# Four residual graph layers on eight cores: fp32 projections for the first two pairs of graphs, and another order of loads and splits

## The chip, the cores and the metric

The kernel runs on one Trainium2 chip, as one program on all eight cores. Each core computes 16 of the 128 graphs; the weights are repeated on each, and no core talks to another. The metric is the device time in microseconds of the slowest core.

## The reference, cut to what matters

For 128 graphs of 128 nodes with 256 features there are four layers, each followed by a residual sum and a layer norm:

```python
x = layernorm(x + L0(x, nodemask, adj, adj, W_qkv, W_out, b_out))
x = layernorm(x + L1(x, adj, W))          # relu(cat[x, adj x / degree] W)
x = layernorm(x + L2(x, adj, Wv, ...))    # graph diffusion, three steps
x = layernorm(x + L3(x, adj, W, a))       # graph attention
# L0, for each graph, 8 heads of 64:
q, k, v = split(x @ W_qkv)
attn = softmax(mask(q k^T / 8)) * 0.33 + 0.33 * adj + 0.33 * exp(-adj)
out = (attn v) @ W_out + b_out
```

The change is in L0: in how `x @ W_qkv` is computed for the first four graphs of a core, and in the order of what is around it.

## The kernel before, in words

The program is written out by hand for each engine, with semaphores between them, and each engine takes its steps strictly in the order in which they are written. `program` calls, for each engine, a start (`tensor_start`, `scalar_start`, `vector_start`, `gpsimd_start`) and then 16 slots of layer 0, one for each graph (`tensor`, `scalar`, `vector`, `gpsimd` with g = 0 to 15). The other layers follow in slots of their own.

Layer 0 works on pairs of graphs, m = 0 to 7. The projection of a pair is six pieces: QA, QB, KA, KB (half of the heads of Q or K, for both graphs, 256 columns wide) and V0, V1 (V of one graph, 512 columns). `PIECE_ORDER` is the order of all pieces; two banks of PSUM take them in turn, and ScalarE copies each out (`copy_piece`, line 419) before the bank is used again. The start holds seven pieces, and each slot has up to three (`pieces_beside`).

A piece isn't computed in fp32. x and the weights are both split into an upper and a lower fp16 half, after a division by a scale that comes from the largest magnitude. `split_product` (line 88) adds three products for each of the two blocks of the inner dimension, upper by upper, upper by lower and lower by upper, so that a piece of Q or K is twelve matmuls of 256 columns and one of V six of 512. The scale of a tensor is made in steps on three engines: VectorE reduces to one magnitude for each partition (`magnitude_x` line 511, `magnitude_w` line 605; for V, `sum_v` on ScalarE, line 457), TensorE turns the column into a row (`turn_x`, `turn_w`, by `Spread.turn`, line 147), VectorE takes the largest (line 155) and inverts it, ScalarE writes the upper half (`copy_x_hi` line 404, `copy_w_hi` line 452), VectorE the lower (`copy_x_lo` line 557, `copy_w_lo` line 628). The turns share one half bank; `RUN_ORDER` and `RUNS_BESIDE` number them, and a turn in slot s stands ahead of that slot's output product (`turn_beside`). What is copied out is multiplied by both scales (`scale_back`).

A slot g of layer 0 runs, on TensorE: turn of the weights of graph g in two halves (line 747) with a piece between, score of graph g + 1 (lines 732 and 736), output product of graph g - 1 (line 774), a piece, context of graph g (line 760), a piece. On ScalarE: upper half of x for pair m + 2 in even slots, the copies of the turned weights (line 442) with a piece between, two times four exps of graph g + 1 (line 434), and the rest of the copies. On VectorE: lower half of x, maxima of graph g + 1 (line 562), weighing (lines 569 to 574), residual and statistics. GpSimd makes the gate of the next pair (`make_gate`, lines 344 to 352) from the adjacency and its exponential, adds the bias to x (line 331) and makes the root of the variance. After each slot VectorE takes one entry of the list `preparation` in `program`, which makes the weights of layers 1 to 3 ready.

All loads are issued on SyncE's queue in one order (`sync` of the four layers). The output product waits for `out_loaded`, which counts both b_out and w_out.

```python
PIECES_AT_START = [(0, QA), (0, QB), (0, KA), (0, KB), (1, QA), (1, KA), (0, V0)]
RUN_ORDER = [(X, 0), (W, Q), (W, K), (X, 1), (W, V), (X, 2)]
RUNS_BESIDE = {1: (X, 3), 2: (W1, 0), 3: (X, 4), 5: (X, 5), 7: (X, 6), 8: (W3, 0), 9: (X, 7), 10: (W2A, 0), 11: (W2B, 0)}
```

## Time and profile before

| | |
|---|---|
| time, median of 3 runs | 312.62 us (289.67 to 312.87) |
| profiled execution | 289.36 us |
| span of its cores | 286.2 to 287.6 us |
| mean granted clock of TensorE by core | 0.985 to 0.993 |
| busy: TensorE, VectorE, ScalarE, GpSimd | 91%, 81%, 74%, 50% of the span |
| start of slot 0, 1 and 2 of layer 0 (first turn) | 24.8, 33.3 and 42.4 us |

The profiled execution is of core 2, the slowest. A granted clock of 1.00 is 2.4 GHz, 0.50 is 1.2 GHz. Times in the rows count from the start of the span. The slots of layer 0 last until some 165 us, those of the other layers to the end; the layers overlap by a few slots.

### The profile page before, as it was taken

Reading aid. Unit: us, or ns where it says so; the run is one execution under the profiler, and the core shown is the slowest. Engines: PE = TensorE matmul, PEld = TensorE weight load, DVE = VectorE, ACT = ScalarE, POOL = GpSimd, SP = SyncE. Lnnn points to the kernel's source line nnn. Section 1 sums busy time; section 2 is a strip of 40 time slices with the busy share of each in tenths; the row PEclk is TensorE's granted clock in tenths of the full one; section 3 lists DMA queues with packets and bytes.
Section 4 is the critical chain, followed back from the end, with each engine's and each line's share of the span. In section 5 each row is a group of like instructions: output and inputs, shape, how many; then the busy total and the mean of one; then the engine's idle time right before and its main releaser. Section 6 shows DMA issues by size and latency. Waiting matters only on the chain.

```text
span 287.6 us, 6305 instructions; the slowest of 8 cores (286.2 to 287.6 us)
## 1 busy us (share of the span) xinstructions
PE 261.7 (91%) x1924; PEld 191.8 (67%) x1924; DVE 231.8 (81%) x705; ACT 213.3 (74%) x623; POOL 143.6 (50%) x281
## 2 busy tenths in 40 slices
PE   6797999999999999999999999998999998767860
PEld 6684787777877778787866665555666766545640
DVE  2968879788697998888777669895889997989873
ACT  2586878688786778687798636798788886687864
POOL 1151160541814818145078576458366565276875
PEclk9998999999999999999999999999999999999996
DMA  7898776000000000000043213044121241212413
GB/s 158 224 326 268 187 233 237 0 3 1 3 0 2 0 2 1 3 0 2 0 78 73 39 38 73 19 84 83 36 40 36 40 65 35 49 39 56 127 69 118
DMA packets 31171, 20.48 MB, mean 71 GB/s; under 512 B 26144, under 2 KB 27296, under 8 KB 30752
## 3 DMA queue, kind: packets, MB, share of 16 engines
q1 hardware_dynamic: 31136, 20.06, 27.8%
q8 instruction: 16, 0.26, 0.4%
q14 instruction: 19, 0.16, 0.3%
HBM read 11.67 MB, written 2.10 MB: 48 GB/s over the span
## 4 chain that ended last, share of the span: by engine, by line
issue 35%; POOLq 21%; POOL 16%; PE 15%; DMA 5%; DVE 3%; SPq 2%; ACT 2%; ACTq 0%; DVEq 0%
PE bank L88 9%; DMA a_w_out<-in_w_out 5%; POOLq L882 4%; POOLq L363 4%; POOLq L361 3%; POOL s_x L366 3%; POOL n_y L1476 3%; POOL n_shift L884 3%; POOL a_xb L331 3%; PE bank L1350 2%; PE bank L1356 2%; POOLq L345 2%; POOL a_w_raw L1444 2%; POOLq L877 2%; POOLq L349 2%
## 5 line engine op out<-in xcount | busy, mean ns | idle before, releaser
L434 ACT ACTIVATE bank<-bank,a_negmax 128x128 f32<-128x128 f32 x128 | 44.1, 353 | 12.2 <-DVE a_negmax L562 12.1
L344 POOL TENSOR_TENSOR a_gate<-a_exp_adj,s_adj 128x256 f32<-128x256 f32 x8 | 6.6, 819 | 71.9 <-ACT a_exp_adj L427 71.9
L574 DVE SCALAR_TENSOR_TENSOR a_prob<-bank,a_weight,a_gate 128x128 f32<-128x128 f32 x128 | 36.0, 343 | 1.1
L88 PE MATMUL bank<-a_xt_hi,a_w_hi 128*128 128x256 f16 x128 | 35.3, 276 | 0.0
L88 PE MATMUL bank<-a_xt_lo,a_w_hi 128*128 128x256 f16 x128 | 35.2, 275 | 0.0
L88 PE MATMUL bank<-a_xt_hi,a_w_lo 128*128 128x256 f16 x128 | 35.1, 274 | 0.0
L774 PE MATMUL bank<-a_w_out,a_ctx_t 128*128 128x256 f32 x128 | 30.9, 384 | 0.1
L434 ACT ACTIVATION_READ_ACCUMULATOR bank<-bank,a_negmax 128x1 f32 x128 | 28.1, 219 | 0.0
L562 DVE TENSOR_REDUCE a_negmax<-bank 128x4 f32<-128x512 f32 x32 | 20.6, 684 | 7.8 <-PE bank L736 7.5
L774 PEld LDWEIGHTS bank<-a_w_out,a_ctx_t 128*128 128x128 f32 x128 | 23.5, 193 | 3.4 <-issue 0.3
L890 ACT ACTIVATE s_x<-n_y,n_shift,n_rstd 128x256 f32<-128x256 f32 x41 | 23.9, 591 | 1.1 <-POOL n_shift L884 1.1
L961 DVE TENSOR_TENSOR f_halves<-s_x,f_halves 128x512 f16<-128x512 f32 x24 | 17.8, 746 | 5.1 <-ACT f_halves L954 4.7
L865 DVE BATCH_NORM_STATS2 n_stats<-n_y 128x6 f32<-128x256 f32 x48 | 20.1, 420 | 1.2 <-POOL n_y L1476 0.7
L1629 PE MATMUL bank<-a_xt,d_e_att 128*128 128x256 f32 x32 | 11.1, 429 | 10.2 <-DVE a_xt L1554 7.8
L747 PE MATMUL bank<-s_ident,a_prob 128*128 128x128 f32 x128 | 19.4, 274 | 0.8 <-DVE a_prob L574 0.8
L878 POOL TENSOR_TENSOR n_rstd<-n_veps,s_minus_half 128x2 f32<-128x2 f32 (+1 forms) x25 | 17.8, 712 | 3.7
L442 ACT COPY a_prob_t<-bank 128x512 f32<-128x512 f32 x32 | 18.4, 581 | 1.2 <-PE bank L747 1.2
L1064 ACT ACTIVATE b_xw<-bank,b_w_scale 128x512 f32<-128x512 f32 x16 | 11.0, 689 | 9.9 <-PE bank L88 6.3
L747 PEld LDWEIGHTS bank<-s_ident,a_prob 128*128 128x128 f32 x128 | 15.3, 141 | 4.5 <-DVE a_prob L574 1.3
L736 PEld LDWEIGHTS bank<-a_k_t,a_q_t 64*128 64x128 f32 x256 | 17.8, 197 | 0.5
L419 ACT ACTIVATE a_k_t<-bank,a_back 128x512 f32<-128x512 f32 x16 | 11.1, 694 | 9.4 <-PE bank L88 9.4
L736 PE MATMUL bank<-a_k_t,a_q_t 64*128 64x128 f32 x256 | 17.7, 281 | 0.0
(202 smaller groups left out, 782.0 us busy)
## 6 DMA issues: line engine op xcount, KB each, us to landing
a_xt<-in_xt SPq DMA_DIRECT2D x8, 256.0 KB, 15.2
s_x<-in_x SPq DMA_DIRECT2D x2, 1024.0 KB, 15.0
result<-s_x SPq DMA_DIRECT2D x7, 256.0 KB, 2.2
a_w_raw<-in_w_qkv SPq DMA_DIRECT2D x3, 512.0 KB, 6.6
s_adj_t<-in_adj_t SPq DMA_DIRECT2D x1, 1024.0 KB, 18.8
s_adj<-in_adj SPq DMA_DIRECT2D x1, 896.0 KB, 15.1
a_w_out<-in_w_out SPq DMA_DIRECT2D x1, 512.0 KB, 13.5
b_w_in<-in_w SPq DMA_DIRECT2D x1, 512.0 KB, 15.1
```

The source lines that it names most:

```text
L88: last = nc.tensor.matmul(dst, left[a][kt], right[b][kt], start=i == 0, stop=i == len(passes) - 1)
L434: last = nc.scalar.activation(block, block, ACT.Exp, bias=self.negmax[s][:, c:c + 1], accum_out=self.rowsum[s][:, c:c + 1])
L442: self.nc.scalar.copy(self.prob_t[s][:].rearrange("p c n -> p (c n)"), self.ps_prob_t[s][:]).then_inc(self.turned_sb, 1)
L562: self.nc.vector.tensor_reduce(self.negmax[s][:], self.ps_score[s][:].rearrange("p (c n) -> p c n", c=HEAD_PAIRS), op=ALU.max, axis=AX.X, ...
L574: last = nc.vector.scalar_tensor_tensor(out=self.prob[s][:, c, :], in0=self.ps_score[s][:, c * N:(c + 1) * N], scalar=self.weight[s][:, c: ...
L736: last = nc.tensor.matmul(self.ps_score[s][:, c * N:(c + 1) * N], self.q_t[m % 2][half(s), c, nodes], self.k_t[m % 2][half(s), c, nodes], ...
L747: last = nc.tensor.transpose(self.ps_prob_t[s][:, c * N:(c + 1) * N], self.prob[s][:, c, :], self.sh.ident[:])
L774: last = nc.tensor.matmul(self.ps_out[:, 0:D], self.ctx_t[:, c, :], self.w_out[:, c, :], start=c == 0, stop=c == HEAD_PAIRS - 1)
L865: return chain.mark(self.nc.vector.bn_stats(self.stats[n % self.DEPTH][:], self.y[n % self.DEPTH][:]))
L878: root = nc.gpsimd.tensor_tensor(self.rstd[:, columns], self.veps[:, columns], self.sh.minus_half[:, 0:count], ALU.pow)
L890: self.nc.scalar.activation(self.sh.x[:, n % G, :], self.y[i][:], ACT.Identity, bias=self.shift[:, i:i + 1], scale=self.rstd[:, i:i + 1]). ...
L961: self.nc.vector.tensor_tensor(self.halves[k % 2][:, :, 1, :], nodes, self.halves[k % 2][:, :, 0, :], ALU.subtract).then_inc(self.lo_done, 1)
```

## The change: what it does

- Pairs 0 and 1 are projected in fp32, straight from the buffers in which x and the weights landed (`project_whole`): for a piece of Q or K four fp32 matmuls of 256 columns, for one of V two of 512. Their pieces are copied out with a constant for a scale. The splits of x for these pairs are gone, with their turns.
- Weights are still split, for pair 2 and on, in later places: the first half of Q and of K in the start, their second halves and V's scale in slot 0, V's halves in slot 1.
- Piece (1, KA) moves from the start into slot 0, and the 15 warm-up matmuls of the start stand in a row.
- Q and K are loaded in halves. V comes behind the second x, the first adjacency and the first two mask rows; b_out, w_out and the first half of x come last.
- The gate casts its mask rows ahead of its wait for the exponential, and waits for the tables only before they are used.
- The preparations of later layers are dealt out anew over VectorE's slots: the largest of w1 from slot 0 to 1, the products of layer 2 from 1 and 2 to 3 and 5, those of layer 3 from 5 and 6 to 6 and 7, the largest of wa from 7 to 9.

```diff
-    values = (m, V0 if r == 0 else V1) if g > 0 else None
+    values = (m, V0 if r == 0 else V1) if g > 0 else (1, KA)
-WEIGHT_ORDER = [(Q, A_COLUMNS), (Q, B_COLUMNS), (K, A_COLUMNS), (K, B_COLUMNS), (V, ALL_COLUMNS)]
-PIECES_AT_START = [(0, QA), (0, QB), (0, KA), (0, KB), (1, QA), (1, KA), (0, V0)]
+WEIGHT_ORDER = [(Q, A_COLUMNS), (K, A_COLUMNS), (Q, B_COLUMNS), (K, B_COLUMNS), (V, ALL_COLUMNS)]
+LOADED_PARTS = [(Q, A_COLUMNS), (Q, B_COLUMNS), (K, A_COLUMNS), (K, B_COLUMNS), (V, ALL_COLUMNS)]
+WHOLE = 2
+PIECES_AT_START = [(0, QA), (0, QB), (0, KA), (0, KB), (1, QA), (0, V0)]
-RUN_ORDER = [(X, 0), (W, Q), (W, K), (X, 1), (W, V), (X, 2)]
+RUN_ORDER = [(W, Q), (W, K), (X, 2), (W, V)]
...
     def sync(self, sp):
-        for i in range(3):
-            sp.dma_start(self.w_raw[:, i], d["w_qkv"][:, i]).then_inc(self.w_loaded[i], 16)
-            if i == 0:
+        for i in range(4):
+            part, columns = LOADED_PARTS[i]
+            sp.dma_start(self.w_raw[:, part, :, columns], d["w_qkv"][:, part, :, columns]).then_inc(self.w_loaded[i], 16)
+            if i == 1:
-        sp.dma_start(self.mask_rows_u8[:], d["nodemask"].unsqueeze(0).to_broadcast([N, G, N])).then_inc(self.mask_rows_loaded, 16)
+        sp.dma_start(self.mask_rows_u8[:, 0:2, :], d["nodemask"][0:2, :].unsqueeze(0).to_broadcast([N, 2, N])).then_inc(self.mask_rows_loaded[0], 16)
+        sp.dma_start(self.w_raw[:, V], d["w_qkv"][:, V]).then_inc(self.w_loaded[4], 16)
+        sp.dma_start(self.mask_rows_u8[:, 2:G, :], d["nodemask"][2:G, :].unsqueeze(0).to_broadcast([N, G - 2, N])).then_inc(self.mask_rows_loaded[1], 16)
+        sp.dma_start(self.xt[:, 2], d["xt"][2]).then_inc(self.xt_loaded[2], 16)
+        sp.dma_start(sh.adj[:, 2:4, :], d["adj"][:, 2:4, :]).then_inc(self.adj_loaded[1], 16)
+        sp.dma_start(self.xt[:, 3], d["xt"][3]).then_inc(self.xt_loaded[3], 16)
+        sp.dma_start(self.w_out[:], d["w_out"]).then_inc(self.out_loaded, 16)
-        sp.dma_start(self.w_out[:], d["w_out"]).then_inc(self.out_loaded, 16)
-        sp.dma_start(self.xt[:, 2], d["xt"][2]).then_inc(self.xt_loaded[2], 16)
-        sp.dma_start(self.xt[:, 3], d["xt"][3]).then_inc(self.xt_loaded[3], 16)
...
     def make_gate(self, pool, m):
+        if m < 2:
+            pool.wait_ge(self.mask_rows_loaded[m], 16)
+            pool.drain()
+        nc.gpsimd.tensor_copy(self.mask_rows[:], self.mask_rows_u8[:, 2 * m:2 * m + 2, :])
-        if m == 0:
-            pool.wait_ge(self.mask_rows_loaded, 16)
-            pool.wait_ge(self.tables, 1)
-        nc.gpsimd.tensor_copy(self.mask_rows[:], self.mask_rows_u8[:, 2 * m:2 * m + 2, :])
-        pool.drain()
+        if m == 0:
+            pool.wait_ge(self.tables, 1)
...
-        nc.scalar.mul(dst, src[:], self.back[m % 3][:, part:part + 1]).then_inc(self.proj_sb, 1)
+        if m < WHOLE:
+            nc.scalar.mul(dst, src[:], SCALE if part == Q else 1.0).then_inc(self.proj_sb, 1)
+        else:
+            act.wait_ge(self.back_done, 1 if m == WHOLE and part != V else m)
+            nc.scalar.mul(dst, src[:], self.back[m % 3][:, part:part + 1]).then_inc(self.proj_sb, 1)
     def exp_of_adj(self, act, m):
-        if m < 2:
+        if m < 3:
...
     def sum_v(self, act):
-        act.wait_ge(self.w_loaded[V], 16)
+        act.wait_ge(self.w_loaded[4], 16)
     def scalar_start(self, act):
-        self.copy_x_hi(act, 0)
-        for part, columns in WEIGHT_ORDER[:4]:
-            self.copy_w_hi(act, part, columns)
-        self.copy_piece(act, 0, QA)
-        self.sum_v(act)
+        for c in (QA, QB, KA, KB):
+            self.copy_piece(act, 0, c)
-        self.copy_piece(act, 0, QB)
-        self.copy_piece(act, 0, KA)
-        self.copy_x_hi(act, 1)
-        self.copy_piece(act, 0, KB)
-        self.copy_w_hi(act, *WEIGHT_ORDER[4])
+        self.copy_w_hi(act, *WEIGHT_ORDER[0])
+        self.exp_scores(act, 0, 1)
-        self.exp_scores(act, 0, 1)
-        self.copy_piece(act, 1, KA)
+        self.copy_w_hi(act, *WEIGHT_ORDER[1])
...
+        if g == 0:
+            self.copy_w_hi(act, *WEIGHT_ORDER[2])
+            self.copy_w_hi(act, *WEIGHT_ORDER[3])
+            self.sum_v(act)
+        if g == 1:
+            self.copy_w_hi(act, *WEIGHT_ORDER[4])
...
-    def vector_start(self, dve, chain):
+    def make_tables(self, dve):
-        self.magnitude_x(dve, 0)
-        self.largest_x(dve, 0)
-        self.scale_x(dve, chain, 0)
-        self.magnitude_w(dve, Q)
-        self.copy_x_lo(dve, 0)
-        self.largest_w(dve, Q)
-        self.scale_w(dve, chain, Q)
-        self.scale_back(dve, 0, slice(Q, Q + 1))
-        self.magnitude_w(dve, K)
-        self.copy_w_lo(dve, 0)
-        self.largest_w(dve, K)
-        self.scale_w(dve, chain, K)
-        self.scale_back(dve, 0, slice(K, K + 1))
-        for number in range(1, 4):
-            self.copy_w_lo(dve, number)
-        self.magnitude_x(dve, 1)
-        self.largest_x(dve, 1)
-        self.scale_x(dve, chain, 1)
-        self.copy_x_lo(dve, 1)
-        self.largest_w(dve, V)
-        self.scale_w(dve, chain, V)
-        self.scale_back(dve, 0, slice(V, V + 1))
-        self.scale_back(dve, 1, slice(0, 3))
+    def vector_start(self, dve, chain):
+        for part in (Q, K):
+            self.magnitude_w(dve, part)
+            if part == Q:
+                self.make_tables(dve)
+            self.largest_w(dve, part)
+            self.scale_w(dve, chain, part)
-        self.copy_w_lo(dve, 4)
+        self.copy_w_lo(dve, 0)
+        self.weigh(dve, chain, 0, 1)
-        self.weigh(dve, chain, 0, 1)
-        self.scale_back(dve, 2, slice(0, 3))
+        self.scale_back(dve, 2, slice(0, V))
+        self.copy_w_lo(dve, 1)
...
+        if g == 0:
+            self.copy_w_lo(dve, 2)
+            self.copy_w_lo(dve, 3)
+            self.largest_w(dve, V)
+            self.scale_w(dve, chain, V)
+            self.scale_back(dve, 2, slice(V, 3))
+        if g == 1:
+            self.copy_w_lo(dve, 4)
...
+        if m < WHOLE:
+            self.project_whole(pe, m, c, dst)
+            return
-            pe.wait_ge(self.xt_lo_done, m + 1)
-        if m == 0 and c != V1:
-            pe.wait_ge(self.w_ready, {QA: 1, QB: 2, KA: 3, KB: 4, V0: 5}[c])
+            pe.wait_ge(self.xt_lo_done, m - WHOLE + 1)
+        if m == WHOLE and c != V1:
+            pe.wait_ge(self.w_ready, {QA: 1, KA: 2, QB: 3, KB: 4, V0: 5}[c])
...
+    def project_whole(self, pe, m, c, dst):
+        nc, x = self.nc, self.xt[:, m]
+        if c == QA:
+            pe.wait_ge(self.xt_loaded[m], 16)
+        if m == 0 and c != V1:
+            pe.wait_ge(self.w_loaded[{QA: 0, QB: 1, KA: 2, KB: 3, V0: 4}[c]], 16)
+        if c in (V0, V1):
+            nodes = slice((c - V0) * N, (c - V0 + 1) * N)
+            for kt in range(KT):
+                last = nc.tensor.matmul(dst[:], x[:, kt, nodes], self.w_raw[:, V, kt, :], start=kt == 0, stop=kt == KT - 1)
+        else:
+            part, first = (Q if c in (QA, QB) else K), (0 if c in (QA, KA) else HEAD_PAIRS // 2)
+            for i in range(2):
+                columns = slice((first + i) * 128, (first + i + 1) * 128)
+                for kt in range(KT):
+                    last = nc.tensor.matmul(dst[:, i * 2 * N:(i + 1) * 2 * N], self.w_raw[:, part, kt, columns], x[:, kt, :],
+                                            start=kt == 0, stop=kt == KT - 1)
+        last.then_inc(self.proj_done, 1)
...
     def tensor_start(self, pe):
-        self.warm_up(pe, WARM_UP)
-        self.turn_x(pe, 0)
-        self.warm_up(pe, WARM_UP)
-        self.turn_w(pe, Q)
-        self.warm_up(pe, WARM_UP)
-        self.turn_w(pe, K)
-        self.warm_up(pe, 2)
+        self.warm_up(pe, 3 * WARM_UP)
+        self.turn_w(pe, Q)
-        self.turn_x(pe, 1)
-        self.turn_w(pe, V)
-        self.warm_up(pe, 2)
+        self.turn_w(pe, K)
-        self.project(pe, 1, KA)
-        self.turn_x(pe, 2)
...
+        if g == 0:
+            self.turn_x(pe, 2)
...
+        if g == 0:
+            self.turn_w(pe, V)
...
     def sync(self, sp):
-        sp.dma_start(sh.adj[:, 2:G, :], d["adj"][:, 2:G, :]).then_inc(self.layer0.adj_loaded[1], 16)
+        sp.dma_start(sh.adj[:, 4:G, :], d["adj"][:, 4:G, :]).then_inc(self.layer0.adj_loaded[2], 16)
     def measure_weights(self, dve, chain):
+        pass
+    def take_magnitudes(self, dve):
...
-        sh.spread.weights[W2A] = self.wa, self.w_most, 1
-        sh.spread.weights[W2B] = self.wb, self.w_most, 2
+        sh.spread.weights[W2A] = self.wa, self.w_most, 2
+        sh.spread.weights[W2B] = self.wb, self.w_most, 1
...
     def multiply_weights(self, dve, chain):
+        self.before.take_magnitudes(dve)
+    def make_products(self, dve, chain):
...
     def sum_weights(self, dve, chain):
+        self.before.w.invert(self.nc, chain)
+    def sum_products(self, dve, chain):
     def measure_a(self, dve, chain):
-        self.wa.magnitudes(self.nc).then_inc(self.w_most, 1)
+        pass
...
     def multiply_weights(self, dve, chain):
+        self.before.sum_products(dve, chain)
+    def make_products(self, dve, chain):
     def sum_weights(self, dve, chain):
+        self.make_products(dve, chain)
+    def sum_products(self, dve, chain):
     def measure_weights(self, dve, chain):
+        self.sum_products(dve, chain)
...
     def split_weights(self, dve, chain):
+        self.before.wa.magnitudes(self.nc).then_inc(self.before.w_most, 1)
     def make_penalty(self, pool, first, count):

```

## Rows read from the trace of the kernel before

**Rows 1.** The page: busy time, share of the span and instructions of each engine.

```profile
PE 261.7 (91%) x1924; PEld 191.8 (67%) x1924; DVE 231.8 (81%) x705; ACT 213.3 (74%) x623; POOL 143.6 (50%) x281
```

**Rows 2.** The table by stretch: length, busy time and instructions by engine, PEclk, DMA share, GB/s.

```profile
24.80:33.28 8.48, 7.73 (x67) 6.15 (x67) 6.35 (x21) 5.13 (x21) 0.00 (x0) 0.80 0.81 207
...
33.28:42.40 9.12, 9.12 (x84) 7.22 (x82) 6.92 (x22) 7.11 (x25) 5.54 (x10) 1.00 0.70 213
```

**Rows 3.** Matmuls in order of time, start: start us, us, operation, count, idle before.

```profile
1.69 2.50 PE L780 MATMUL bank<-s_ident 128*128 128x128 f32 x10 [1.69 <-POOL s_ident L319]
...
4.55 2.08 PE L780 MATMUL bank<-s_ident 128*128 128x128 f32 x10
...
7.83 1.28 PE L780 MATMUL bank<-s_ident 128*128 128x128 f32 x10
...
11.17 0.27 PE L88 MATMUL bank<-a_xt_hi,a_w_hi 128*128 128x256 f16 x1
...
17.90 0.39 PE L732 MATMUL bank<-a_minus_big,a_select 64*128 64x512 bf16 x2 [0.24 <-ACT a_k_t L419]
```

**Rows 4.** The same view of TensorE in slot 1.

```profile
36.92 1.89 PE L774 MATMUL bank<-a_w_out,a_ctx_t 128*128 128x256 f32 x8
...
38.65 0.27 PE L88 MATMUL bank<-a_xt_hi,a_w_hi 128*128 128x256 f16 x1
...
39.85 0.27 PE L88 MATMUL bank<-a_xt_hi,a_w_lo 128*128 128x256 f16 x1
```

**Rows 5.** Instructions of ScalarE in order of time, start and slot 0.

```profile
8.89 1.33 ACT L452 ACTIVATE a_w_hi<-a_w_raw,a_w_inverse 128x512 f16<-128x512 f32 x2 [2.67 <-DVE a_w_inverse L621]
...
13.46 1.04 ACT L457 ACTIVATE a_w_hi<-a_w_raw 128x1024 bf16<-128x1024 f32 x1
...
19.94 0.34 ACT L434 ACTIVATE bank<-bank,a_negmax 128x128 f32<-128x128 f32 x1
...
21.33 0.70 ACT L419 ACTIVATE a_q_t<-bank,a_back 128x512 f32<-128x512 f32 x1
...
26.72 0.72 ACT L404 ACTIVATE a_xt_hi<-a_xt,a_x_inverse 128x512 f16<-128x512 f32 x1 [2.14 <-DVE a_x_inverse L546]
...
27.35 1.05 ACT L442 COPY a_prob_t<-bank 128x512 f32<-128x512 f32 x2
```

**Rows 6.** The chain of waits in order of time, its longest piece of DMA.

```profile
7.07 13.46 DMA a_w_out<-in_w_out
```

**Rows 7.** Instructions of GpSimd in order of time, the first gate.

```profile
14.98 0.72 POOL L344 TENSOR_TENSOR a_gate<-a_exp_adj,s_adj 128x256 f32<-128x256 f32 x1 [6.55 <-ACT a_exp_adj L427]
...
17.30 1.43 POOL L352 TENSOR_SCALAR a_gate<-a_gate,a_row_lambda,a_row_uniform 128x128 f32<-128x128 f32 x2 [0.19 <-issue]
```

**Rows 8.** Instructions of VectorE in order of time, slot 0.

```profile
22.88 1.12 DVE L574 SCALAR_TENSOR_TENSOR a_prob<-bank,a_weight,a_gate 128x128 f32<-128x128 f32 x4
...
26.02 0.28 DVE L155 TENSOR_REDUCE a_x_max<-bank 128x1 f32<-128x128 f32 x1
```

**Rows 9.** The same view of VectorE in slots 6, 7 and 9.

```profile
88.94 1.19 DVE L1427 TENSOR_REDUCE d_w_in<-s_prods 128x4 f32<-128x1024 f32 x1
...
99.27 0.73 DVE L106 TENSOR_REDUCE d_w_most<-d_w_in 128x1 f32<-128x512 f32 x2
...
118.71 0.23 DVE L1437 CAST d_ident<-s_ident 128x128 bf16<-128x128 f32 x1
```

**Rows 10.** Matmuls of TensorE in order of time, turns of magnitudes in slots 8 and 10.

```profile
100.45 0.43 PE L147 MATMUL bank<-s_ident,d_w_most 128*128 128x128 f32 x2
...
118.81 0.43 PE L147 MATMUL bank<-s_ident,c_wa_most 128*128 128x128 f32 x2
```

**Rows 11.** The table by stretch, single microseconds of slot 0.

```profile
25.00:26.00 1.00, 0.41 (x4) 0.17 (x2) 1.00 (x4) 0.00 (x0) 0.00 (x0) 1.00 0.83 269
...
27.00:28.00 1.00, 1.00 (x10) 0.91 (x10) 0.52 (x1) 1.00 (x3) 0.00 (x0) 0.50 0.77 170
...
29.00:30.00 1.00, 1.00 (x7) 0.73 (x6) 0.90 (x2) 0.17 (x1) 0.00 (x0) 0.50 0.94 230
```

More of the change, by code:

```diff
@@ L270, in __init__ @@
         self.rdeg_done = sem("rdeg_done")
[L271 to L272 removed]
+        self.w_loaded = [sem(f"w_loaded{i}") for i in range(len(LOADED_PARTS))]
+        self.out_loaded, self.mask_loaded = map(sem, "out_loaded mask_loaded".split())
+        self.mask_rows_loaded = [sem(f"mask_rows_loaded{i}") for i in range(2)]
         self.xt_loaded = [sem(f"xt_loaded{m}") for m in range(PAIRS_OF_GRAPHS)]
[L274 removed]
+        self.adj_loaded = [sem(f"adj_loaded{i}") for i in range(3)]
         (self.mask_made, self.mask_turned, self.tables, self.v_summed, self.w_most_done, self.x_most_done, self.w_scaled, self.w_hi_done, self.w_ready, self.x_scaled, self.back_done,
@@ L603, in magnitude_w @@
     def magnitude_w(self, dve, i):
-        dve.wait_ge(self.w_loaded[i], 16)
+        for half in (2 * i, 2 * i + 1):
+            dve.wait_ge(self.w_loaded[half], 16)
         self.nc.vector.tensor_reduce(self.w_most[:, i:i + 1], self.w_raw[:, i], op=ALU.max, axis=AX.XY,
@@ L965, in turn @@
         if k < self.FIRST:
-            sp.wait_ge(self.layer0.xt_lo_done, k + 1)
+            if k < WHOLE:
+                sp.wait_ge(self.layer0.proj_done, 1 + PIECE_ORDER.index((k, V1)))
+            else:
+                sp.wait_ge(self.layer0.xt_lo_done, k - WHOLE + 1)
         elif k < self.FIRST + self.BUFFERS:
@@ L1038, in split_high @@
     def split_high(self, dve, chain):
-        self.w.invert(self.nc, chain)
+        self.after.make_products(dve, chain)
     def split_low(self, dve, chain):
```

16 lines of the change are left out of this document (6 added, 10 removed).

## The prediction

> **What bounds the kernel now.** I read four views in this order. The page's busy shares come first: TensorE is busy for 91% of the span [rows 1]. A share over the whole span does not say where it is short of work, so the table by stretch comes next. From 33.28 us on, a slot of the first layer (one graph) takes 9.12 us and the matmuls fill all of it, at full granted clock; the slot before it, 24.80 to 33.28, is busy for 7.73 of 8.48 us and runs at a granted clock of 0.80 [rows 2]. A gain ahead of 33.28 us is therefore passed on whole, and later every matmul time added, or wait of TensorE, costs its full length. VectorE is busy for 6.92 us and ScalarE for 7.11 us of such a slot, so both have some 2 us of air [rows 2].
>
> Third, the matmuls in order of time, for the stretch ahead of the slots. The ten warm-up matmuls of the first two batches last to 6.63 us, at some 0.21 us a record; those of the third run at half that. The first projection starts at 11.17 and the first score at 17.90 us [rows 3]. The time between is the splitting of x and of the weights: largest magnitude, scale, upper half on ScalarE, lower half on VectorE, one behind the other. The change removes this from the start. Fourth, the orders of ScalarE and VectorE around slot 0, since that is where the work goes that is moved.
>
> **The price of a piece.** No row shows a projection in fp32, but the output product has its shape: four fp32 matmuls of 256 columns, in eight records, from 36.92 to 38.65 us, 1.73 us. A split piece is twelve records from 38.65 to 39.85 plus one spacing of 0.11, so 1.31 us [rows 4]. Each piece costs TensorE 0.42 us more. For V the two matmuls have 512 columns, for which no row exists: from below the 1.31 us of the split form (nothing lost), from above half as much again as the four 256-column matmuls of the row, 2.6 us, should one long matmul hide less than two short ones. I take 1.73, the same columns in the same type as the row, to which it is nearest. ScalarE copies a piece with a constant scale instead of one per partition; a copy without a scale took 0.52 us in a pair, a scaled step of the same size 0.72 alone [rows 5], and I keep 0.6 to 0.7.
>
> **The start.** The 30 warm-up records run in a row from 1.69 us. 23 of them fit until 6.63 at 0.213 us, the other seven end at 7.4 at full clock or 8.1 at half; I take 7.5. Then QA to 9.2 and QB to 10.9, the two turns, KA to 12.9, KB to 14.6. Is the data there? All 4100 KB up to w_out landed by 20.53 us [rows 6], 200 KB/us. Ahead of and with K's second half stand 1284 KB, so some 6.4 us, 8 with the latency of a transfer; V stands at 2212 KB and 11.1 us, the third x pair at 2692 and 13.5, w_out at 3716 and 18.6, x at 4740 and 23.7. None is late for its reader: w_out is read in slot 1, V from 18.4. Four more issues on SP's queue delay the loads behind them by about 2 us, and nobody waits for those before slot 1. POOL's add_bias moves to 23.7 and stands ahead of a gate that waits for ScalarE until 34 anyway.
>
> ScalarE copies KB by 15.4 us; the score starts at 15.45 against 17.90 [rows 3], a gain of 2.4, and ends at 16.7. ScalarE then has exp of adj and one weight half (0.66, hidden while the score runs), and from 17.35 two groups of four exps, 1.39 us each [rows 5]; VectorE's maxima end at 18.0. The gate has its cast moved ahead: 3.75 us before [rows 7], now 3.2, so from 15.8 to 19.0. VectorE weighs graph 0 at 19.2 + 1.12 [rows 8] = 20.35, second half at 21.9. TensorE starts slot 0 at 20.4, against 24.8: **4.4 us gained**.
>
> **Slot 0.** TensorE alone would take 8.9 us (three pieces in fp32 are 5.2, two turns and a score 2.4, the context 1.1, small turns 0.2), to 29.3. But ScalarE's order is longer. Its first step, the upper half of x for pair 2, needs the scale of that pair: VectorE reads x at 21.9 to 22.5, TensorE turns it behind (1, KA) and the second turn at 23.3, and 0.7 us lies from VectorE's maximum to ScalarE's start, as in before [rows 8, 5]. So ScalarE, whose two turned copies, projection copies and exps stand in order behind it, sits until 24.2. Then: upper half 0.65, copy, piece, copy 1.7, which gives 26.55; the change puts two weight halves, 1.33, and the sum over V, 1.14, ahead of the exps of graph 1: 29.0. Exps of one half 1.4, weighing 0.45 + 1.12: turn (1, 0) at **32.05**, against 33.28. Of the 4.4 us, 1.2 are left, and TensorE is idle from 29.5 to 32.0. What is late next is the sum of V, its turn on TensorE at 29.1 and V's scale at 35.6 us; ScalarE needs that at 35.8, so it costs nothing, with 0.2 to spare.
>
> **Slots 1 to 3.** One piece in each is still fp32 (V1 of pair 0, V0 and V1 of pair 1): 3 x 0.42 = 1.26 us, on the path. V's upper half (two halves' time at most, 1.33 [rows 5]) comes ahead of slot 1's exps, within ScalarE's 2 us of air; V's lower half and the maximum over w1 (1.2 each) come at its end on VectorE, and w1's turn in slot 2 finds it done by 45.5 against 45.7 us. Nothing for these.
>
> **Slots 7 to 10.** The preparations of the later layers move. In slot 7 the reduction over the products of layer 3 (1.19 us) moves in front of the maximum over its weights, which started at 99.27 and took 0.73. TensorE's turn of that maximum was at 100.45; the maximum is now ready only at 99.27 + 1.25 + 0.73 = 101.25: 0.8 us of waiting. In slot 9 the maximum over wa comes behind the lower half and the copy of the identity, 118.9 + 0.73 = 119.65, for a turn that stood at 118.81: 0.85 us [rows 9, 10]. Both waits are on the engine that bounds. The other moved preparations (slots 2, 3, 5, 6) change VectorE's order by 1.2 us at most, within its 2 us of air [rows 2], and I cost them at nothing; if that is gone, 0.2 each.
>
> **The sum** from the profiled execution's own 289.36 us (span 287.6): -1.2 at the start of slot 1, +1.26 for the fp32 pieces, +1.65 for the two waits: +1.7, so **291.0 us**. Between the bounds (warm-up to 8.1 us, V pieces at 1.31 or 2.6, waits of nothing to twice the size) the sum goes from 289 to 293. The median of the runs shown is 312.62; two of the three lie there, and the profiled execution belongs to the third, 289.67. The sum doesn't say in which group a new median falls.
>
> **Rivals.** *The clock falls.* In before, TensorE was busy 0.41 of the microsecond from 25 and between 27 and 30 us ran at a granted clock of 0.50, which is 1.2 GHz: three full rows, 1.5 us lost, 1.6 with the edges [rows 11]. The new kernel avoids that dip, as slot 0 is dense, but has the idle 2.5 us from 29.5; if the clock falls behind it, slot 1 runs part of its matmuls at half speed. It decides from an idle stretch as large as before's 2 to 3 us. Then 291.0 + 1.6 = **292.6 us**, slower than before by 1.1%. For it: the length is about that of before; against it: dense work right ahead. The Trainium skill, "TensorE: Matmul & The Clock Gate", section "HAM oscillation", says that an array left idle is throttled again and meets its next work cold; by that rule, rather than the sum's, 292.6 is the result. The trace agrees, at 0.50 behind the thin stretch.
>
> *ScalarE does not hold slot 0.* If the exps of graph 1 start while TensorE still has work, slot 1 starts at 29.3, not 32.05: 291.0 - 2.75 = **288.2 us**; 286.6 if the waits of slots 8 and 10 are hidden too. For it: in before ScalarE idled 2.14 us ahead of the upper half of x [rows 5], room that the added steps could fill if the scale came earlier. Against it: seven steps stand in one order behind that scale, and in the new order too it comes last.
>
> *The change does not bring the start forward.* If the half transfers land as late as slot 0's need, or the array stays at half clock through the fp32 pieces, the first score is where it was, and the extra 2.5 us on ScalarE and the rest come on top: 291.0 + 2.4, **293.4 us**. Against it: 1284 KB at 200 KB/us.
>
> **How the numbers follow.** My forecast, with its own range of 289 to 292, has 0.45; the falling clock 0.27; ScalarE not holding 0.15; no earlier start 0.05; anything else 0.08. A measurement here can tell about 2%, 5.8 us: 283.6 to 295.1 around 289.36. All four named cases lie inside it. Faster gets 0.05 (all from the last and the lower edge of the third), slower 0.08, no change 0.87. The range starts at 286.5, the lower end of the ScalarE case, and has to reach 312.62 + 3.2 = 316 for a median that falls with the two longer runs; without that it would end at 294.5.
>
> **What would show it.** The first projection near 7.5 us and the first score near 15.5; slot 0 at 20.4; the upper half of x for pair 2 waiting until 24.2; turn (1, 0) at 32; slots 1 to 3 at 9.5 us and the rest at 9.1; TensorE waiting some 0.8 us at the turns of layer 3's and wa's maxima. The prediction is wrong if slot 0 is over at 29 us, if fp32 pieces are longer than 1.8 us, or if the loads of V or w_out are waited for.

## The result: 8.6% slower than before's undisturbed executions

| | before | after |
|---|---|---|
| time, median of the executions | 301.14 us (312.62, 312.87, 289.67, 288.88) | 314.86 us (314.78 to 315.47, four) |
| ratio to before | | 1.086, interval 1.083 to 1.089 |
| profiled execution, span of its slowest core | 289.36, 287.6 us | 314.78, 312.8 us |
| mean granted clock by core | 0.985 to 0.993 | 0.892 to 0.896 |
| start of slots 0, 1, 2 and 14 | 24.81, 33.28, 42.40, 151.78 us | 22.36, 34.09, 45.58, 177.25 us |

Executions with cores at a lower granted clock are left out of the ratio where the same kernel has others, so it compares the 289 us of before with a changed kernel whose executions all had the lower clock; against before's two at 312.6 and 312.9 us it would be 1.007.

The page of the changed kernel: busy time by engine and, in 40 slices, the granted clock. They answer to [rows 1].

```profile
span 312.8 us, 6176 instructions; the slowest of 8 cores (311.7 to 312.8 us)
PE 290.3 (93%) x1874; PEld 209.5 (67%) x1874; DVE 226.8 (72%) x692; ACT 212.8 (68%) x621; POOL 140.4 (45%) x281
...
PEclk9988888888888888888888999999999999999996
```

ScalarE is busy as long as before (212.8 for 213.3 us), VectorE 5 us less. TensorE has 50 instructions fewer and is busy 28.6 us longer. The clock row says why: eights from the third slice to the 22nd. The table by stretch of the same kernel, core 6 (length, busy time and instructions of PE, PEld, DVE, ACT, POOL, granted clock, DMA share, GB/s), answers to [rows 2] and gives the two edges:

```profile
11.00:12.00 1.00, 1.00 (x6) 0.67 (x5) 0.35 (x3) 0.60 (x1) 0.33 (x1) 1.00 1.02 396
12.00:13.00 1.00, 1.00 (x6) 0.85 (x5) 0.90 (x5) 0.00 (x0) 0.00 (x0) 0.84 1.03 357
13.00:14.00 1.00, 1.00 (x6) 0.84 (x5) 0.80 (x1) 0.14 (x1) 0.00 (x0) 0.81 1.47 192
60.00:175.00 115.00, 115.00 (x846) 86.47 (x846) 80.18 (x243) 77.47 (x256) 42.39 (x81) 0.81 0.03 6
...
176.00:177.00 1.00, 1.00 (x7) 0.45 (x6) 0.93 (x3) 0.59 (x1) 0.91 (x2) 1.00 0.00 0
```

In the middle of the fp32 pieces the clock goes from 1.00 to 0.81, a value that stands in none of the rows read before, and it comes back only in slot 13, with slots 14 and 15 of layer 0 still to come and TensorE still busy. All eight cores do the same: they fall between 11 and 13 us and are back between 172 and 176 us. The matmuls in order of time (start, us, operation, count) show the fall inside two equal groups of 16:

```profile
7.73 3.62 PE L746 MATMUL bank<-a_xt,a_w_raw 128*128 128x256 f32 x16
...
11.55 4.37 PE L746 MATMUL bank<-a_xt,a_w_raw 128*128 128x256 f32 x16
```

The loss adds up from slot starts. Slot 2 starts 3.2 us later than before. The twelve slots from there to slot 14 take 131.67 us for 109.38, that is 10.97 for 9.12 each, or 22.3 us more. Together 25.5, and the spans differ by 25.2. From 60 to 175 us TensorE is busy for 115.00 us, so the waits forecast for slots 8 and 10 are gone: at 0.81 the other engines have the air to be in time.

### The profile page after: what moved, and what is told of

Same layout as the page of the kernel before. It is cut to its first block, busy times and chain, and to the rows that moved or that the text cites. A ratio compares the mean times of both kernels' runs of the same rounds, so it can differ in the third digit from the quotient of the medians.

```text
span 312.8 us, 6176 instructions; the slowest of 8 cores (311.7 to 312.8 us)
## 1 busy us (share of the span) xinstructions
PE 290.3 (93%) x1874; PEld 209.5 (67%) x1874; DVE 226.8 (72%) x692; ACT 212.8 (68%) x621; POOL 140.4 (45%) x281
## 4 chain that ended last, share of the span: by engine, by line
issue 41%; POOLq 17%; POOL 14%; PE 14%; DMA 5%; DVE 3%; SPq 3%; ACT 2%; DVEq 0%; ACTq 0%
PE bank L88 9%; DMA s_x<-in_x 5%; POOLq L905 3%; POOLq L371 3%; POOL a_w_raw L1487 3%; POOLq L369 2%; PE bank L1385 2%; POOL n_shift L907 2%; PE bank L1391 2%; POOL a_xb L338 2%; POOLq L353 2%; POOL n_y L1519 2%; POOLq L357 2%; POOL s_x L374 2%; POOLq L373 2%
## 5 line engine op out<-in xcount | busy, mean ns | idle before, releaser
L802 PE MATMUL bank<-a_w_out,a_ctx_t 128*128 128x256 f32 x128 | 35.9, 431 | 0.0
L802 PEld LDWEIGHTS bank<-a_w_out,a_ctx_t 128*128 128x128 f32 x128 | 26.6, 218 | 4.6 <-issue 0.2
L88 PE MATMUL bank<-a_xt_lo,a_w_hi 128*128 128x256 f16 x96 | 29.4, 306 | 0.0
L88 PE MATMUL bank<-a_xt_hi,a_w_hi 128*128 128x256 f16 x96 | 29.3, 305 | 0.0
L88 PE MATMUL bank<-a_xt_hi,a_w_lo 128*128 128x256 f16 x96 | 29.2, 305 | 0.0
L775 PE MATMUL bank<-s_ident,a_prob 128*128 128x128 f32 x128 | 22.1, 302 | 1.0 <-DVE a_prob L584 0.8
L775 PEld LDWEIGHTS bank<-s_ident,a_prob 128*128 128x128 f32 x128 | 17.6, 155 | 7.8 <-issue 4.3
L764 PEld LDWEIGHTS bank<-a_k_t,a_q_t 64*128 64x128 f32 x256 | 19.8, 218 | 0.6
L788 PE MATMUL bank<-a_prob_t,a_v 128*64 128x128 f32 x256 | 20.0, 306 | 0.0
L788 PEld LDWEIGHTS bank<-a_prob_t,a_v 128*64 128x64 f32 x256 | 15.7, 152 | 4.8 <-issue 4.8
```

The source lines that it names most:

```text
L88: last = nc.tensor.matmul(dst, left[a][kt], right[b][kt], start=i == 0, stop=i == len(passes) - 1)
L764: last = nc.tensor.matmul(self.ps_score[s][:, c * N:(c + 1) * N], self.q_t[m % 2][half(s), c, nodes], self.k_t[m % 2][half(s), c, nodes], ...
L775: last = nc.tensor.transpose(self.ps_prob_t[s][:, c * N:(c + 1) * N], self.prob[s][:, c, :], self.sh.ident[:])
L788: last = nc.tensor.matmul(self.ps_ctx[64 * s:64 * s + 64, c * N:(c + 1) * N], self.v[m % 2][:, gg, first:first + DH], self.prob_t[s][:, c, ...
L802: last = nc.tensor.matmul(self.ps_out[:, 0:D], self.ctx_t[:, c, :], self.w_out[:, c, :], start=c == 0, stop=c == HEAD_PAIRS - 1)
```

## The experiments

"After" is the changed kernel, "before" the one before it. The two questions were what the change does at full clock, and what brings 0.81. Every later group of runs had executions of before beside it on its chip, seven chips in all; the record doesn't number the chip of the first measurement. Below, a core has fallen in an execution when its granted clock, as the mean of the span, is 0.95 or less; the other cores lie at 0.97 or more. In 7 of the 101 executions of before two or four cores had fallen. Shorter stretches at 0.81 hardly move that mean and show only in a profile.

**The fp32 pieces alone**, on the kernel before (splits still made, start in the old order):

```diff
+        if m < 2:
+            self.project_whole(pe, m, c, dst)
+            return
```

> The kernel before with one thing of the change: pairs 0 and 1 are projected in fp32 from the landed buffers; splits, order, transfers and warm-up stay as before (the splits of these pairs are still made and not used). Three theories on the granted clock of 0.81 that the changed kernel has from 12.8 to 175 us. Fp32 theory: the fp32 projections bring it, so all runs of this kernel have it, near 313 to 318 us. Density theory: the unbroken busy stretch of TensorE from 1.7 us on brings it; this kernel keeps the two gaps of over 1 us in its start, so its runs are spread as those of before, 289 + 12 x 0.42 = 294 us or some 316. Chance theory: any kernel falls in some of its executions, the changed one too; mixed here as well.

294.62 us (four executions), ratio 1.015 (1.009 to 1.021). Twelve pieces by 0.42 us give 5.0 us; the three executions without fallen cores lie 4.1 us above before's (294.14 for 290.04). In the fourth cores 0 to 3 fell to a mean of 0.88 (322.43 us), as in 2 of before's 13 beside it. So on this chip the fp32 pieces by themselves don't make 314.86. They do come with 0.81 for a while: in the profiled execution, of 294.14 us, all eight cores fell at 25 us, around the seventh fp32 piece, cores 0 to 3 for 4 us and cores 4 to 7 for 15 us. Core 1 and then core 4 by stretch:

```profile
26.00:27.00 1.00, 0.90 (x8) 0.51 (x8) 0.86 (x5) 0.32 (x2) 0.00 (x0) 0.81 0.88 161
30.00:31.00 1.00, 1.00 (x13) 0.67 (x13) 0.58 (x3) 1.00 (x8) 0.00 (x0) 1.00 0.63 186
```

```profile
26.00:27.00 1.00, 1.00 (x5) 0.43 (x4) 0.93 (x4) 0.21 (x1) 0.00 (x0) 0.81 1.05 368
38.00:39.00 1.00, 1.00 (x6) 0.57 (x4) 0.00 (x0) 0.21 (x1) 0.85 (x2) 0.81 0.65 221
41.00:42.00 1.00, 1.00 (x6) 0.89 (x5) 1.00 (x2) 0.54 (x3) 0.55 (x1) 1.00 0.96 301
```

Cores 0 to 3 of this execution end at 288.9 to 290.2 us, cores 4 to 7 at 291.0 to 292.4.

**A dense start alone**, on the kernel before: its later warm-ups doubled (`WARM_UP = 10`, the first batch left at 5), so that TensorE is loaded through the splitting.

> The kernel before with the two gaps of TensorE in its start filled: 10 warm-up matmuls ahead of the turn for Q and 10 ahead of that for K, in place of 5; no fp32 projection. Density theory: TensorE is busy without a gap of note from 1.7 to 17 us, so all runs fall to a granted clock of 0.81 and take some 313 us. Fp32 theory: as before, runs at 289 us and runs at 313 us. Chance theory: the same.

289.69 us (ten), 0.998 (0.995 to 1.0005), no core fell, and in the profile no core is at 0.81 in its start or slots. So a start kept busy with the identity didn't bring it on this chip.

**Fewer warm-ups, or a pause ahead of K's pieces**, on after:

```diff
-        self.warm_up(pe, 3 * WARM_UP)
+        self.warm_up(pe, WARM_UP)
...
+        pe.wait_ge(self.w_scaled, 1)
         self.project(pe, 0, KA)
```

> The changed kernel with 5 warm-up matmuls in place of 15, so TensorE idles from 4 us until the first half of Q has landed at some 5.5 us and starts its projections at 1.2 GHz. Density theory: the clock stays at 1.00, or falls in some runs only; then the time shows what the rest of the change is worth: 312.8 us less 19% of the 162 us at 0.81 is 282 us, and by my prediction's sum 291. Fp32 theory: all runs at 0.81, some 314 us.

> The changed kernel with one more wait: TensorE begins the first half of K (line 820) only when the scale of Q is there, so it idles some 1 us at 11.5 us, as before did twice in its start. Density theory: with the gap ahead of the point where the clock fell (12.8 us), some or all runs stay at 1.00 and take 283 to 292 us. Fp32 theory: all runs fall, some 315 us.

293.52 us (1.012; 1.008 to 1.017) and 295.12 us (1.018; 1.013 to 1.023), no core fell, and neither profile has 0.81. The pause was there, the figure in the bracket of this matmul row of the second:

```profile
12.67 3.72 PE L746 MATMUL bank<-a_xt,a_w_raw 128*128 128x256 f32 x16 [0.93 <-DVE a_w_inverse L632]
```

It looked as if either edit kept the clock up. They had no control, which the next run gave, on another chip.

**After, unchanged**

> The changed kernel itself, on the chip of these runs: if the start of the changed kernel is the cause, TensorE's granted clock falls to 0.81 at 12 to 13 us on all cores in every run, some 315 us. If the fall belongs to the chip or to chance, some runs stay near 293 us, the time of the changed kernel with 5 warm-up matmuls.

293.27 us (293.12 to 293.47, four), 1.012 (1.008 to 1.016), no core fell. Four executions at 314.8 us in the first measurement, four at 293.3 on this chip: the same program. The two edits above had therefore shown nothing about 0.81, and this run is what the prediction had been about. The matmuls of core 5 in order of time, with the idle time before in brackets:

```profile
7.09 3.62 PE L746 MATMUL bank<-a_xt,a_w_raw 128*128 128x256 f32 x16
...
15.32 0.39 PE L760 MATMUL bank<-a_minus_big,a_select 64*128 64x512 bf16 x2 [0.58 <-ACT a_k_t L427]
...
18.36 1.88 PE L740 MATMUL bank<-a_w_raw,a_xt 128*128 128x512 f32 x4
...
20.79 0.63 PE L775 MATMUL bank<-s_ident,a_prob 128*128 128x128 f32 x4 [0.55 <-DVE a_prob L584]
...
29.61 0.27 PE L147 MATMUL bank<-s_ident,a_w_most 128*128 128x128 f32 x1
31.96 0.33 PE L775 MATMUL bank<-s_ident,a_prob 128*128 128x128 f32 x1 [2.08 <-DVE a_prob L584]
```

and ScalarE of the same core, whose wait ahead of the upper half of x holds what stands behind it:

```profile
24.44 0.72 ACT L412 ACTIVATE a_xt_hi<-a_xt,a_x_inverse 128x512 f16<-128x512 f32 x1 [2.53 <-DVE a_x_inverse L556]
...
28.77 0.34 ACT L445 ACTIVATE bank<-bank,a_negmax 128x128 f32<-128x128 f32 x1
```

The start gives 4.0 us (20.79 for 24.81), and ScalarE's late exps take most of it back: slot 1 starts at 31.96, 1.32 us ahead of before. Behind the 2.08 us of idleness the clock falls to half, as in before's slot 0 [rows 11], where it did so on cores 2 and 4 and on no other. The table by stretch of this core:

```profile
30.00:31.00 1.00, 0.00 (x0) 0.00 (x0) 0.62 (x3) 1.00 (x7) 0.00 (x0) 1.00 0.84 267
...
33.00:34.00 1.00, 1.00 (x3) 0.42 (x2) 1.00 (x4) 0.91 (x3) 0.49 (x1) 0.56 0.87 164
34.00:35.00 1.00, 1.00 (x2) 0.23 (x1) 1.00 (x2) 0.00 (x0) 0.86 (x2) 0.50 0.76 117
35.00:36.00 1.00, 1.00 (x5) 0.66 (x3) 0.90 (x6) 0.55 (x1) 0.82 (x2) 0.50 0.86 210
36.00:37.00 1.00, 1.00 (x12) 0.74 (x12) 0.10 (x1) 0.74 (x3) 1.00 (x3) 0.73 1.10 216
...
31.96:43.20 11.24, 11.23 (x79) 8.01 (x80) 8.59 (x29) 8.23 (x26) 6.12 (x10) 0.85 0.97 268
```

Slot 1 takes 11.24 us for 9.12: 0.42 for its fp32 piece, 1.7 for the clock. It is not so on every core. All eight idle for 2.07 to 2.09 us ahead of slot 1; cores 0 to 3 and 5 fall to half, cores 4, 6 and 7 stay at 1.00, and slot 1 of core 4 takes 9.59 us (32.40 to 41.99). The slowest core is one that fell. Slots 2 and 3 take 0.70 and 0.44 more, and the waits view (waited for: total, times, longest) has both forecast waits:

```profile
PE bank L147 <- DVE d_w_most L106: 1.2, 1, 1.2
...
PE bank L147 <- DVE c_wa_most L106: 0.4, 1, 0.4
```

-1.32 + 2.12 + 0.70 + 0.44 + 1.24 + 0.45 = +3.6 us; the spans differ by 3.7 (291.3 for 287.6).

**The same on four chips.** To see how often 0.81 comes, after ran again, with other kernels, on three further chips.

> The changed kernel once more, in a call of its own with the one below. The granted clock of 0.81 came in four executions of four in the first measurement, and in none of four in the second (293.3 us). Theory that the change brings the fall: it falls in clearly more executions than the kernel before beside it. Theory that it belongs to the chip and to chance: both fall equally seldom or equally often.

> The changed kernel again, to count on what share of its executions, and on which cores, the granted clock falls to 0.81. So far: four of four on all cores, none of four, one of six on one die. If the change brings it: clearly more than in the kernel before beside it. If it is chip and chance: none or few, 293.2 us otherwise.

> The changed kernel on one more chip. Chip and chance theory: 293.2 us at full clock, and if this chip lets the clock fall at all, then in the kernel before too. Theory that the change brings it: falls here and not in the kernel before beside it.

293.13 us (six; one of them 314.19, with cores 4 to 7 at 0.89), 1.011; 293.24 (six), 1.012; 293.42 (seven), 1.009 (1.005 to 1.012). With the first of these four chips, 1 of 23 executions had fallen cores, about as often as before's. (In the profile of the last chip cores 4 and 5 are at 0.81 for some 3 us, from 21 us on.) At full clock the change costs 0.9 to 1.2% on each chip, less than the 2% that a measurement was taken to tell, but with every interval above 1. In the four profiles 16 of 32 cores had the half clock behind slot 0 (5, 2, 5 and 4 of eight), so the slowest of eight has it nearly always. The idleness was as long on all 32, 2.07 to 2.10 us; what differs is when it ended. The 14 cores whose slot 1 began by 32.12 us all fell to half. Of the 18 that began it from 32.21 us on, two did, the two that had been at 0.81 shortly before. So it is the cores in the lead that are held back, and in the profile above they end only 0.2 to 1.2 us behind those that stayed up (290.4 to 291.3 for 290.1 to 290.2 us). Why the time decides, no run here shows.

**The data of the fp32 matmuls, and more of them.** The first replaces the operands of pair 0's Q and K matmuls by the identity (that part of the result is left out). The other two repeat the matmuls of pair 0 twice more, with the real data and with the identity.

> The changed kernel with the same instructions, but the 16 fp32 matmuls of pair 0's Q and K multiply the identity by the identity instead of weights by x (so Q and K of the first pair are not computed, and its scores are of other numbers). Theory of operands: it is dense fp32 work on real numbers, not a busy TensorE as such, that brings the clock to 0.81, so here it stays at 1.00 and the time is 292 to 295 us. Theory of the unbroken stretch: busy is busy, so it falls as in the changed kernel, 315 us.

> The changed kernel with each fp32 matmul of pair 0's Q and K done three times over (same operands, same result): 32 more matmuls, an unbroken fp32 stretch of 21 us from 7.7 us on in place of 7 us. At full clock it costs 13.8 us, 307 us. Theory that dense fp32 work on real numbers, started on all cores together, brings 0.81: the fall comes in most executions, 325 to 335 us. Theory of chip and chance: as in the changed kernel, few.

> As p1_longer_fp32, but the 32 added matmuls multiply the identity by the identity. At full clock 307 us. Theory of the operands: the fall is rarer than in p1_longer_fp32. Theory that a busy TensorE is enough: the same share as there.

292.9 us (1.0105); 310.08 us (1.0705; 1.067 to 1.074) and 308.43 us (1.064; 1.061 to 1.067), no core at 0.81 through the layer in any. The 32 added matmuls are 13.8 us long and cost 16.8 and 15.2 us over after on the same chip. In the profiles the two forms differ in the clock. With the real data all eight cores fall to 0.81 between 15 and 17 us, cores 4 to 7 for 5 us and cores 0 to 3 for 15 us; with the identity no core does. The same stretch on core 0 of each, the real data first:

```profile
16.00:31.00 15.00, 14.92 (x58) 12.06 (x56) 2.09 (x8) 1.37 (x3) 0.00 (x0) 0.81 0.98 303
```

```profile
16.00:31.00 15.00, 14.42 (x80) 12.18 (x80) 2.70 (x11) 2.71 (x5) 0.87 (x2) 1.00 0.98 259
```

The means agree in the other executions: in each of the five with real data at least two cores lie at 0.977 or below, in the four with the identity no core lies below 0.984. So on this chip more fp32 matmuls on real numbers bring 0.81 for a while, where as many on the identity don't. The fall through the layer, 325 to 335 us, came with neither. The first of the three forms tells nothing, as after didn't fall on its chip either.

**The scale of x for pair 2 earlier**, with five warm-ups: its magnitude ahead of graph 0's maxima, its turn ahead of piece (1, QA). The second run also puts the preparations of the later layers back into before's order.

```diff
+        self.magnitude_x(dve, 2)
         self.maximum(dve, 0, 0)
...
+        self.turn_x(pe, 2)
         self.project(pe, 1, QA)
         self.project(pe, 0, V0)
```

> The changed kernel with 5 warm-up matmuls (293.5 us) and the scale of x of pair 2 made in the start: its magnitude ahead of the maxima of graph 0, its turn right behind the score. Theory that ScalarE's order behind the late scale is what holds slot 0: the upper half of x starts with slot 0, turn (1, 0) comes 2 to 3 us earlier, the fall to 1.2 GHz behind the idle stretch goes or shrinks, 289.5 to 291 us. If ScalarE's other added steps hold it, the time stays at 293 us.

> The same as c3_early_x_scale, and the products of layers 2 and 3 and the largest of wa back in the slots of VectorE that they had before or one beside. If TensorE's waits at the turns of layer 3's and wa's magnitudes in slots 8 and 10 cost what I forecast (0.8 and 0.85 us), it is 1.2 to 1.7 us below c3_early_x_scale, some 288.5 us; if they are hidden, equal to it.

293.32 us (ten, 1.010; 1.007 to 1.0135) and 291.54 us (ten, 1.005; 1.001 to 1.009). Three executions of the first had the four cores of one die at a mean of 0.82 to 0.95. The scale came too early; the waits view of the first, core 1:

```profile
PE bank L147 <- DVE a_x_most L521: 2.9, 1, 2.9
```

VectorE on the same core had waited for the load of x itself:

```profile
17.46 0.69 DVE L521 TENSOR_REDUCE a_x_most<-a_xt 128x1 f32<-128x512 f32 x1 [3.23 <-DMA a_xt<-in_xt]
```

Everything of slot 0 stood behind that turn, and behind the wait this core ran at the half clock from 18 to 24 us. The old preparations alone are worth 1.6 us (293.13 and 291.54 us without the executions with fallen cores); the waits of slots 8 and 10 are gone.

**The scale behind the maxima**: magnitude behind `copy_w_lo(0)`, largest and scale between the two weighings, the turn behind (0, V0); old preparations; 15 warm-ups.

> The changed kernel (15 warm-up matmuls) with the scale of x of pair 2 made a little earlier only: its magnitude behind the maxima of graph 0 and the first lower half, its turn behind piece (0, V0), its largest between the two weighings, so that nobody waits for the landing of that x as in c3_early_x_scale; and the preparations in their old slots. Theory of the late scale: ScalarE's upper half of x starts near 21.7 us in place of 24.4, turn (1, 0) near 29.7 in place of 32.0, no idle stretch of 2 us and no fall to 1.2 GHz behind it, waits at the turns in slots 8 and 10 gone: 293.3 - 2.3 - 1.6 - 1.7 = 287.7 us, below the kernel before. If other steps of ScalarE hold slot 0, it stays near 291.5 us.

289.69 us (twelve, one of them 298.64 with cores 4 to 7 at a mean of 0.95), 0.998 (0.996 to 1.0006). In core 4 the upper half of x starts at 21.63 instead of 24.44 us and slot 1 at 29.61 instead of 31.96, with no idleness ahead of it:

```profile
21.63 0.77 ACT L412 ACTIVATE a_xt_hi<-a_xt,a_x_inverse 128x512 f16<-128x512 f32 x1
...
29.61 0.65 PE L775 MATMUL bank<-s_ident,a_prob 128*128 128x128 f32 x4
```

But cores 0 and 1, and only these, were at 0.81 for 14 us and ended 3.5 and 2.9 us behind core 4. Four other executions, of 290.06 to 290.71 us, have two or four cores with the same mean of 0.98 and spans of 287 to 289 us; the six that are left take 288.4 to 289.3. Spans by core of the profiled one, then core 0 by stretch:

```profile
core 0: 288.9 us, clock 0.982
core 1: 288.3 us, clock 0.980
core 2: 285.1 us, clock 0.993
...
core 4: 285.4 us, clock 0.994
```

```profile
21.00:22.00 1.00, 0.43 (x3) 0.15 (x2) 0.96 (x5) 1.00 (x4) 0.00 (x0) 0.88 1.05 326
...
25.00:30.00 5.00, 5.00 (x44) 3.93 (x42) 3.38 (x7) 5.00 (x18) 0.54 (x1) 0.81 1.03 343
...
36.00:37.00 1.00, 1.00 (x18) 0.93 (x14) 0.00 (x0) 1.00 (x2) 1.00 (x3) 0.92 0.93 174
```

**Each half of that alone**, on after: the old preparations; and the scale behind the maxima.

> The changed kernel with the preparations of layers 2 and 3 back in their old slots (or one beside), nothing else. The prediction puts 0.8 and 0.85 us of waiting of TensorE on the moved ones, at the turns in slots 8 and 10; the changed kernel at full clock showed 1.24 and 0.45 us. If these waits cost their full length: 293.3 - 1.7 = 291.6 us. If they are made up for later: 293.3 us.

> The changed kernel with the scale of x of pair 2 made behind the maxima of graph 0 and turned behind piece (0, V0), nothing else. Theory of the late scale: turn (1, 0) near 29.6 us in place of 32.0, no fall to 1.2 GHz behind it: 293.3 - 2.3 - 1.6 = 289.4 us. If the gain is lost again by slot 3, it is at 291 us or more.

Here it was as in the first measurement. Medians 314.81 us (five) and 314.15 us (six), and every one of the eleven executions had fallen cores, so there is no ratio at full clock. (In one of the second form cores 4 to 7 had 0.81 as the mean of the whole span, and took 327 to 329 us.) Seven executions of before beside them: 289.83 us, one at 311.82. The spans of the second's profile:

```profile
core 3: 311.5 us, clock 0.896
core 4: 287.6 us, clock 0.991
core 5: 288.1 us, clock 0.992
core 6: 310.7 us, clock 0.895
core 7: 310.4 us, clock 0.894
```

Cores 4 and 5 stayed at full clock beside 6 and 7. The same stretch on core 4 and on core 6:

```profile
60.00:175.00 115.00, 112.70 (x935) 85.15 (x933) 93.83 (x275) 86.11 (x272) 54.54 (x92) 1.00 0.09 18
```

```profile
60.00:175.00 115.00, 115.00 (x845) 86.19 (x845) 81.91 (x249) 77.73 (x255) 42.54 (x80) 0.82 0.03 6
```

Cores fell in pairs (0-1, 2-3, 4-5, 6-7): 32 of 44 pairs in these eleven executions, 1 of 28 in before's seven, on one chip. In both profiles it begins at 11 to 13 us, in pair 0's fp32 pieces and ahead of all that either edit moves. So on this chip the new start, which both forms share with after, does bring the fall; after itself wasn't run on it. The cores that stayed up time the halves: 288.2 to 289.4 us with the old preparations and 287.2 to 288.3 with the scale, against 290.1 to 291.3 in the profile of after at full clock. That is 1.9 and 3 us, for 1.7 and 3.9 forecast.

**Both halves and five warm-ups**: the scale behind the maxima, the old preparations, `warm_up(pe, WARM_UP)`.

> The version with the scale of x behind the maxima and the preparations in their old slots, with 5 warm-up matmuls in place of 15. On a chip that lets the clock fall it shows whether the shorter busy start falls less often than h1_after_fifth; otherwise both forms of this version take the same, 288.4 to 290 us, as e3_after_warm5 and the changed kernel did.

> The version of h2_scale_warm5 once more, on whatever chip comes. If it is one like that of k1_old_preps_only, where forms of the changed kernel fell to 0.81 on pairs of cores in all executions, it shows whether the shorter start (5 warm-up matmuls, then an idle stretch until the first weights land) keeps the clock at 1.00 where 15 in a row did not: theory of the unbroken start, 288.8 us; theory that the fp32 projections themselves are enough, 312 us or more. On any other chip: 288.8 us again.

288.83 us (nine), 0.993 (0.990 to 0.996), and on another chip 288.59 us (twelve), 0.996 (0.994 to 0.998). None of the twelve had fallen cores there, before had in 3 of 17, and neither profile shows 0.81. It is the one version that beats both kernels, though before by 0.4 to 0.7% only. Neither chip was one on which after is known to fall, so whether it stays up there wasn't tried.

## Why the prediction was wrong

**The start: right.** First projection 7.1 to 7.7 us (7.5), an fp32 piece 1.72 (1.73), also for V with its 512 columns, first score 15.32 (15.45), slot 0 at 20.79 (20.4), no load waited for by slot 0.

**Slot 0: right.** ScalarE waits to 24.44 (24.2), exps from 28.77 (29.0), turn (1, 0) at 31.96 (32.05).

**Slots 1 to 3 and the two waits: right in size.** 0.42 to 0.44 a slot, w1's turn 0.2 us late where nothing was forecast; waits of 1.24 and 0.45 us (0.8 and 0.85), 1.69 in sum (1.65).

**The clock behind the idle stretch: missed in the forecast, right as a rival.** The likeliest case left it out because slot 0 is dense; it came all the same, on half of the cores, and the time is that of the slowest. It gave 1.7 us (1.6), and the rival's 292.6 us stands against 293.1 to 293.4. That is near in part by luck: the cores that fell had been in the lead, so the kernel lost some 1.1 us by it in the profile shown (291.3 for 290.2). The step behind the 0.27 was to read the clock from one core: before's own trace has the half clock in slot 0 on two cores of eight, its slowest among them, and on three others at 9 to 12 us, which says that it comes on some cores only and that eight of them try.

**The step that failed: every length was taken from rows at a granted clock of 1.00, and the clock was held to be no matter of the change.** Two of the three times shown of before lay 23 us above its profile. The prediction widened its range to 316 for them, without which it would end at 294.5, so that 314.9 lies inside only by this; and it said that the sum doesn't tell in which group a median falls, but made no case of it: the whole 8.6% had no rival, and "no change" got 0.87. Its price stood in the times, 312.6 us. What could not be read off any row is how the change moves its chance, from 2 of 4 executions to 4 of 4 in the first measurement, from 1 of 7 to 11 of 11 for two near forms on one chip, and not to be seen on four others.

On this the trace and a page can be put side by side. The granted clock fell to 0.81 at 11 to 13 us on all cores in the first measurement and stayed there until 172 to 176 us. The Trainium skill, "TensorE: Matmul & The Clock Gate", section "Seeing it yourself", has a peak-current limiter that takes a whole die to 13/16 of full clock once three of its cores run dense matmuls. The level agrees, 0.81. The condition doesn't: before's TensorE works without a pause from 60 to 140 us on all eight cores, at 1.00 in its profile, and cores fell in 7 of its 101 executions only. Nor does the die: cores 4 and 5 stood at 0.99 beside 6 and 7 at 0.895. By the page's rule, as an estimate from the times above, both kernels would have been at 313 to 315 us, and the change worth less than 1%.

**What is shown, and what stays open.** That the new start can bring the fall through layer 0 is shown on one chip (32 of 44 pairs of cores against 1 of 28, side by side). That fp32 matmuls on real numbers can bring 0.81 for 4 to 15 us is shown as well: all eight cores had it with more of them and none with as many on the identity, and in one profile all eight had it with the pieces alone on before, while the profile of before with twice the warm-ups has none. In after it begins some 4 us behind the first of them. That the long fall has the same cause is an inference from this. What makes it last 160 us in one measurement, some microseconds in another, and not come at all in most, is open; so is whether that goes by the chip or by the moment, as each chip was measured once. A part of the warm-ups isn't ruled out either: forms with five of them fell in 3 of 45 executions, but none was run where the long fall was common. That it is a limit on current is the page's account; no run here measures it.

## What to carry to other kernels

A sum of instruction lengths holds for one granted clock. Where executions of the kernel before stand 8% apart, read the clock by core first, and by microsecond on every core, since a mean of 0.98 can hide 14 us at 0.81. Make the lower one a case with its own price and chance, and time the change on several chips with the old kernel beside it before any edit is credited with a cure. In a start of engines that work in strict order, look for the value that comes last at the head of the longest queue: a scale moved 2.8 us earlier was worth 3 us, while put in front of slot 0 it made TensorE wait 2.9. A preparation that is moved has a reader; the row of that reader's turn prices the move: 1.65 us forecast, 1.69 measured.

## What the runs showed of the hardware

- TensorE's clock has a third level, 0.81. It comes by pairs of cores or on all of them. In the profiles it lasted 3 to 5 us (cores 4 and 5 of after on one chip, cores 4 to 7 with the longer fp32 stretch), 14 or 15 us, or 160 us (after); in two executions it is the mean of the whole span on four cores (327 to 329 us).
- At 0.81 a slot takes 10.97 us instead of 9.12. That is 1.20 times and not 1/0.81, 1.23.
- Real operands matter: 32 more fp32 matmuls on x and the weights brought 0.81 on eight cores of eight, 32 on the identity on none.
- How often the fall lasts through the layer changed with the measurement for one and the same program: 4 of 4 executions in the first, 1 of 23 on four chips later.
- At 0.81 the 1.7 us of waits in slots 8 and 10 are gone, as the other engines don't slow down with TensorE: an exp of ScalarE takes 351 ns in the mean and 353 in before, a matmul of the output product 431 and 384.
- The same 2.08 us without a matmul, behind 22 us of nearly unbroken work, were followed by 0.50 for some 3 us on 16 of 32 cores (1.7 us lost) and by nothing on the others; the cores that were earliest had it.
- An fp32 piece of two matmuls with 512 columns takes 1.72 us, one of four with 256 columns 1.73 us.
